# Windowed attention in a six-layer pass: scores of two groups of windows in one call, one rotation operation, weight parts in two buffers, new instruction order

## The diff under test

`scores(n, T)` takes the place of two calls `scores(n, u)`. It writes two banks, one for each group, in eight tiles of 64 rows by 32 columns of the array; the mask is brought in by eight products of 64 by 32 instead of one of 128 by 128 for each bank. The second group's heads are swapped within each pair in the score bank, and `values` reads them back so. The rotation is one DVE operation of 128x1024 outputs that reads the bank by a broadcast, and POOL's addition swaps the halves as it reads. `w_hi` and `w_lo` have two buffers, and one of six chunks is split in each of six of a layer's eight steps. PSUM banks are given by tables, so a bank serves several stages, most semaphores are split by buffer, `DEEP` is 5 instead of 4, and the order on all engines is another.

```diff
-DEEP = 4
-QK_BANK, V_BANK = (2, 0, 1, 2, 0, 2, 0, 2), (1, 0, 1, 1)
+DEEP = 5
+SPLIT_FROM = 1
+QK_BANK, T_BANK = (2, 5, 0, 2, 1, 3, 2, 3), (4, 1, 4, 1, 3, 4, 5, 0)
+V_BANK, P_BANK, O_BANK = (5, 2, 5, 2), (0, 0, 4, 1), (4, 0, 4, 0)
+S_BANK, W_BANK, H_BANK = (6, 7), (5, 5), (3, 3, 1)
+XIN_BANK, N_BANK, D_BANK = 4, 1, 2
...
-        w_hi = sb("w_hi", QKV, F32R)
-        w_lo = sb("w_lo", QKV, F32R)
+        w_hi = sb("w_hi", 2 * QKV, F32R)
+        w_lo = sb("w_lo", 2 * QKV, F32R)
...
-            def next_lo(n, c):
-
-                if n % SEQS == SEQS - 1 and n < STEPS - 1:
-                    split_lo(layer(n) + 1, c)
+            def next_lo(n):
+
+                c = n % SEQS - SPLIT_FROM
+                if 0 <= c < WCH and layer(n) < DEPTH - 1:
+                    split_lo(layer(n) + 1, c)
...
             def add(n, i):
...
-                g.tensor_tensor(rot[:, i * CH:(i + 1) * CH], t1[:, b:b + CH], t2[:, b:b + CH], ALU.add)\
-                 .then_inc(s_add, 1)
+                g.tensor_tensor(rot[:, i * CH:(i + 1) * CH].rearrange(halves, z=2, c=HD),
+                                parts[:, b:b + CH].rearrange(halves, z=2, c=HD),
+                                parts[:, b + CH:b + 2 * CH].rearrange(halves, z=2, c=HD)[:, :, ::-1, :], ALU.add)\
+                 .then_inc(s_add[i % 2], 1)
...
             def rotate(n, i):
...
-                d.tensor_tensor(heads(t1[:, b:b + CH]), heads(src),
-                                table(n, kind, T).unsqueeze(1).to_broadcast([P, CHH, DH]), ALU.mult)
...
-                d.tensor_tensor(t2[:, b:b + CH].rearrange(halves, z=2, c=HD),
-                                src.rearrange(halves, z=2, c=HD)[:, :, ::-1, :],
-                                signed.unsqueeze(1).to_broadcast([P, CHH, 2, HD]), ALU.mult).then_inc(s_rot, 1)
+                d.tensor_tensor(parts[:, b:b + 2 * CH].rearrange("p (w h c) -> p w h c", w=2, c=DH),
+                                heads(bank[QK_BANK[i]][:, :]).unsqueeze(1).to_broadcast([P, 2, CHH, DH]),
+                                rt5[:, layer(n), z, :, T, :].unsqueeze(2).to_broadcast([P, 2, CHH, DH]), ALU.mult)\
+                 .then_inc(s_rot[i % 2], 1)
...
-            def scores(n, u):
-                T, al = u // 2, 1 - u % 2
...
-                mm(pS[:, :], identh[:, :],
-                   mask[:, first * 128:first * 128 + 128].unsqueeze(1).to_broadcast([P, PAIRS // 2, 128]),
-                   stop=False)
+            def scores(n, T):
...
+                for odd in range(2):
+                    for hh in range(2):
+                        for b in range(2):
+                            first = 128 * int(T == 0 and b == 1)
+                            r, o = 64 * hh, 64 * odd + 32 * (hh ^ b)
+                            mm(bank[S_BANK[b]][o:o + WIN, :], identh[r:r + DH, r:r + WIN],
+                               mask[r:r + DH, first:first + 128].unsqueeze(1).to_broadcast([DH, PAIRS // 2, 128]),
+                               stop=False)
                 for half in range(PAIRS // 2):
                     for s in range(2):
-                        w = 4 * T + al + 2 * s
                         c = half * 128 + s * 64
                         for odd in range(2):
                             pair = 2 * half + odd
-                            for hh in range(2):
-                                r, o = 64 * hh, 64 * odd + 32 * hh
-                                last = mm(pS[o:o + WIN, c:c + 64],
...
+                            for b in range(2):
+                                w = 4 * T + 1 - b + 2 * s
+                                for hh in range(2):
+                                    r, o = 64 * hh, 64 * odd + 32 * (hh ^ b)
+                                    last = mm(bank[S_BANK[b]][o:o + WIN, c:c + 64],
+                                              qt3[r:r + DH, pair, WIN * w:WIN * w + WIN],
+                                              kt3[r:r + DH, pair, WIN * w:WIN * w + 64],
+                                              start=False, stop=half == PAIRS // 2 - 1)
-                last.then_inc(s_s, 1)
+                last.then_inc(s_s[T], 1)
```

More of the change, by code:

```diff
@@ L61, in nth, with upto, done @@
     return max(0, n * per + e)
+def upto(per, n, i):
+    return max(0, n * (per // 2) + i // 2 + 1)
+def done(n):
+    return max(0, n + 1)
 def live(n):
@@ L182, in program @@
         s_xl = sem("s_xl")
-        s_qk = sem("s_qk")
+        s_qk = sems("s_qk", 8)
         s_vp = sems("s_vp", 4)
[L185 to L194, removed]
+        s_sq = sems("s_sq", 2)
+        s_rot = sems("s_rot", 2)
+        s_n2 = sems("s_n2", 2)
+        s_add = sems("s_add", 2)
+        s_n2c = sems("s_n2c", TILES)
+        s_log = sems("s_log", TILES)
+        s_root = sems("s_root", TILES)
+        s_half = sems("s_half", TILES)
+        s_newton = sems("s_newton", TILES)
+        s_rn = sems("s_rn", TILES)
         s_sc = sems("s_sc", 8)
@@ L199, in program @@
         s_vb = sems("s_vb", TILES)
[L200 to L212, removed]
+        s_s = sems("s_s", TILES)
+        s_max = sems("s_max", 2)
+        s_sub = sems("s_sub", 2)
+        s_exp = sems("s_exp", 2)
+        s_sum = sems("s_sum", 2)
+        s_rec = sems("s_rec", 2)
+        s_p = sems("s_p", 2)
+        s_pt = sems("s_pt", 2)
+        s_pte = sems("s_pte", 2)
+        s_av = sems("s_av", 2)
+        s_ot = sems("s_ot", 4)
+        s_wo = sems("s_wo", TILES)
+        s_mid = sems("s_mid", TILES)
         s_xs = sems("s_xs", 2)
@@ L254, in heads @@
             return a.rearrange("p (h c) -> p h c", c=DH)
-        def table(n, kind, T):
-            off = layer(n) * (4 * TILES * DH) + (kind * TILES + T) * DH
-            return rtab[:, off:off + DH]
+        rt5 = rtab[:, :].rearrange("p (l z w t c) -> p l z w t c", l=DEPTH, z=2, w=2, t=TILES)
         def over(a, k, w):
@@ L293, in _, with weights @@
                   .then_inc(s_const, 16)
-            def weights(l):
+            def weights(l, part):
                 p = l % 2
[L297 to L301, removed]
+                if part == 0:
+                    sp.wait_ge(s_w, max(0, l - 1) * 16 * WLOADS)
+                    sp.dma_start(w_o[:, p * PAIRS * P:(p + 1) * PAIRS * P].rearrange("p (a c) -> p a c", a=PAIRS),
+                                 Wo[l * INNER:(l + 1) * INNER, :].rearrange("(a p) c -> p a c", p=P)).then_inc(s_w, 16)
+                elif part == 1:
+                    sp.dma_start(w_1[:, p * 2 * HID:(p + 1) * 2 * HID], W1[l * P:(l + 1) * P, :]).then_inc(s_w, 16)
+                elif part < 5:
+                    j = part - 2
                     rows = width(j)
@@ L305, in weights @@
                       .then_inc(s_w, 16)
-                o = (p * HCH + HCH - 1) * P
-                sp.dma_start(w_2[HLAST:HLAST + 1, o:o + P], b2[l:l + 1, :]).then_inc(s_w, 16)
+                else:
+                    o = (p * HCH + HCH - 1) * P
+                    sp.dma_start(w_2[HLAST:HLAST + 1, o:o + P], b2[l:l + 1, :]).then_inc(s_w, 16)
             def qkv_weights(l):
-                for c in range(WCH):
-                    sp.wait_ge(s_wl[c], l)
+                sp.wait_ge(s_wl, l * WCH)
                 sp.dma_start(w_new[:, :], Wqkv[l * P:(l + 1) * P, :]).then_inc(s_wq, 16)
@@ L319, in _ @@
                                  allow_slow_non_contiguous=True).then_inc(s_const, 16)
-            weights(0)
-            weights(1)
+            for l in range(2):
+                for part in range(WLOADS):
+                    weights(l, part)
             qkv_weights(1)
@@ L360, in later_weights, with later_qkv @@
             def later_weights(n):
-                if n % SEQS == 0 and 0 < n // SEQS < DEPTH - 1:
-                    l = n // SEQS + 1
+                l, k = n // SEQS + 1, n % SEQS
+                if n < SEQS or l >= DEPTH:
+                    return
+                if k == 0:
                     sp.wait_ge(s_xready, n)
-                    weights(l)
+                if k < 3:
+                    weights(l, 2 * k)
+                    weights(l, 2 * k + 1)
+            def later_qkv(n):
+                l, k = n // SEQS + 2, n % SEQS
+                if k == SEQS - 1 and l < DEPTH:
                     qkv_weights(l)
@@ L370, in iteration @@
             def iteration(n):
+                if live(n):
+                    load_x(n)
+                if live(n - 2):
+                    copy_v1(n - 2)
+                if live(n - 3):
+                    load_xs(n - 3)
+                if live(n - 1):
+                    copy_v0(n - 1)
                 if live(n - 5):
                     later_weights(n - 5)
[L373 to L380, removed]
+                if live(n - 2):
+                    later_qkv(n - 2)
             for n in range(STEPS + DEEP):
@@ L414, in _ @@
             sc = scales[:, :].rearrange("p (z l c) -> p z l c", z=2, l=DEPTH)
-            for z in range(2):
+            for k in range(4):
                 for T in range(TILES):
```

(255 more changed lines are left out.)

574 lines of the change are left out of this document (206 added, 368 removed).

## What the kernel has to compute

```python
def attn_layer(x, Wqkv, qs, ksc, Wo):
    q, k, v = jnp.split(x @ Wqkv, 3, -1)          # 16 heads of 64 each
    q, k = l2norm(q) * qs, l2norm(k) * ksc
    q = q * cos * scale + rotate_half(q) * sin * scale
    k = k * cos * inv + rotate_half(k) * sin * inv
    out = local_attention(q, k, v)                # windows of 32, keys of this and the previous window
    return out @ Wo

def ffn_layer(x, g, bln, W1, b1, W2, b2):
    hg = layernorm(x) * g + bln
    a, gate = jnp.split(hg @ W1 + b1, 2, -1)
    return a * gelu(gate) @ W2 + b2

for i in range(6):
    x = attn_layer(shift_tokens(x), ...) + x
    x = ffn_layer(shift_tokens(x), ...) + x
```

## Baseline

| | before |
|---|---|
| time, median of 3 (lowest to highest) | 1684.72 us (1682.6 to 1685.66) |
| span of the profiled execution | 1679.6 us |
| PE busy | 1604.1 us (96%) |
| DVE busy | 1329.0 us (79%) |
| ACT busy | 1302.3 us (78%) |
| POOL busy | 1245.4 us (74%) |
| chain that ended last, PE's share | 84% |

### Its profile

The page is one execution under the profiler, slowest core; times in us unless marked ns, Lnnn a source line. Parts: engine busy times, 40 slices in busy tenths (PEclk is TensorE's granted clock), DMA queues, the critical chain, the costliest instruction groups (busy, mean ns, idle before and its releaser), DMA issues.

```text
span 1679.6 us, 65463 instructions
## 1 busy us (share of the span) xinstructions
PE 1604.1 (96%) x25744; PEld 1334.2 (79%) x25744; DVE 1329.0 (79%) x2750; ACT 1302.3 (78%) x2550; POOL 1245.4 (74%) x1213
## 2 busy tenths in 40 slices
PE   3789999999999999999999999999999999999995
PEld 2668888888888888788788888888888888888884
DVE  5678788878878887888888788878878887887862
ACT  2567888887788888788888788888878888788774
POOL 3378777877777887777878777887877787787761
PEclk9989999999999999999999999999999999999998
DMA  5111211111321111312111311211221111112111
GB/s 140 45 27 31 59 31 30 46 44 31 93 59 31 30 45 45 93 30 58 32 31 43 110 31 30 57 33 31 79 73 31 30 47 44 30 38 52 30 47 35
DMA packets 90059, 79.78 MB, mean 48 GB/s; under 512 B 65562, under 2 KB 76830, under 8 KB 88990
## 3 DMA queue, kind: packets, MB, share of 16 engines
q1 hardware_dynamic: 89758, 75.60, 17.2%
HBM read 17.91 MB, written 1.05 MB: 11 GB/s over the span
## 4 chain that ended last, share of the span: by engine, by line
PE 84%; DVE 4%; issue 3%; ACT 3%; POOL 2%; SPq 2%; DMA 2%; ACTq 0%; DVEq 0%; POOLq 0%
PE bank L1045 68%; PE bank L1154 9%; PE bank L1184 5%; DMA xin<-x_tok 1%; POOL rot L449 1%; PE bank L1216 1%; POOL w_lo L429 1%; PE bank L1125 1%; DVE t L876 1%; SPq L318 1%; DVE t L872 0%; ACT es L651 0%; DVE x_tok L799 0%; SPq L290 0%; POOL rot L440 0%
## 5 line engine op out<-in xcount | busy, mean ns | idle before, releaser
L440 POOL TENSOR_TENSOR rot<-t 128x512 f32<-128x512 f32 x384 | 488.6, 1278 | 110.7 <-DVE t L876 110.7
L449 POOL TENSOR_TENSOR rot<-rot,rnorm 128x512 f32<-128x512 f32 x384 | 394.9, 1044 | 82.7 <-DVE rnorm L902 82.5
L1045 PE MATMUL bank<-w_hi,x_hi 128*128 128x512 f32 x576 | 278.7, 484 | 9.6 <-DVE t L876 8.1
L455 POOL TENSOR_TENSOR es<-es,r 128x512 f32<-128x512 f32 x192 | 200.4, 1044 | 101.2 <-DVE r L926 96.6
L659 ACT ACTIVATE pz<-bank 64x512 f32<-64x512 f32 x384 | 225.5, 587 | 58.3 <-PE bank L1184 53.6
L876 DVE TENSOR_TENSOR t<-bank,rtab 128x512 f32<-128x512 f32 x384 | 261.2, 680 | 0.0
L885 DVE TENSOR_REDUCE n<-sq 128x8 f32<-128x512 f32 x384 | 256.4, 671 | 5.7 <-ACT sq L598 5.2
L872 DVE TENSOR_TENSOR t<-bank,rtab 128x512 f32<-128x512 f32 x384 | 260.3, 678 | 0.0
L598 ACT ACTIVATE sq<-bank 128x512 f32<-128x512 f32 x384 | 227.0, 591 | 24.4 <-PE bank L1045 20.7
L1154 PE MATMUL bank<-ident,rot 128*128 128x128 f32 x1536 | 234.9, 276 | 7.9 <-POOL rot L449 5.1
L1045 PE MATMUL bank<-w_hi,x_lo 128*128 128x512 f32 x576 | 229.3, 398 | 0.0
(11 more groups left out here) (88 smaller groups left out, 2795.2 us busy)
## 6 DMA issues: line engine op xcount, KB each, us to landing
vb<-v SPq DMA_DIRECT2D x96, 384.0 KB, 3.6
w_new<-in_Wqkv SPq DMA_DIRECT2D x6, 1536.0 KB, 8.4
vb<-v SPq DMA_DIRECT2D x48, 128.0 KB
w_o<-in_Wo SPq DMA_DIRECT2D x6, 512.0 KB
xin<-x_tok SPq DMA_DIRECT2D x48, 64.0 KB, 2.1
xs<-x_tok SPq DMA_DIRECT2D x48, 64.0 KB, 2.3
xin<-x_tok SPq DMA_DIRECT2D x48, 56.0 KB, 3.0
xs<-x_tok SPq DMA_DIRECT2D x48, 56.0 KB, 2.9
```

Source lines behind the costliest of these rows:

```text
L440: g.tensor_tensor(rot[:, i * CH:(i + 1) * CH], t1[:, b:b + CH], t2[:, b:b + CH], ALU.add)\
L449: g.tensor_tensor(c, c, over(r, CHH, DH), ALU.mult).then_inc(s_sc[i], 1)
L455: g.tensor_tensor(e, e, over(r8[:, (u % 2) * PAIRS:(u % 2 + 1) * PAIRS], PAIRS, DH), ALU.mult)\
L1045: return t.matmul(o, l, r, start=start, stop=stop, skip_group_check=True)
```

## On the chip

Faster: a run takes 2.6% less time than it did.

| | before | after |
|---|---|---|
| time, median | 1685.19 us | 1642.2 us |
| ratio, 95% interval | | 0.9738 (0.9719 to 0.9756) |
| span of the profiled execution | 1679.6 us | 1638.9 us |
| PE busy | 96% | 92% |
| DVE busy | 79% | 83% |

The kernel is 43 us faster, where 120 us were forecast. Three rows of the page after say where to look: total busy time and count, the chain, and, in the list of costly groups, PE's score products with the idle time ahead of them (the last two columns).

The account below looks back on a forecast made before the run. The prediction took PE to bound the kernel, busy for all 32.60 us of a plain stretch. From 1684.7 us it took 127 (scores and mask) and 18 (splits) and added 25 (bubbles): 1565 us, range 1530 to 1640.

Parts of the forecast that it names:

- Eight tiles side by side, two groups for the price of one, 2.04 us per step: PE's score products: with eight distinct tiles, two groups cost about what one costs, 2.04 us less per step.
- by issue: Likeliest miss, in PE's scores: issue keeps eight tiles from overlapping more than four did; time near 1640 us.
- The mask, 0.6 us per step: PE's mask products: from four times 0.32 us to two times 0.35 us, 0.6 us less per step.
- Splits spread over a layer, 18 us: POOL at layer changes: spreading splits returns 3 to 4 us per layer, about 18 us for five changes.
- The rotation, about 0.05 us per product pair: DVE's joined rotation saves little: nearly 1.15 us, against two operations starting 0.59 us apart.
- Bubbles of 0.5 us per step, by DVE's load: New idle time on PE, with DVE at 89% instead of 82%: 0.5 us per step, 25 us in all.
- A few us for the deeper pipeline: Cost of the deeper pipeline over the whole kernel: a few us more.

## Review

### Why the prediction was wrong

Forecast were 1565 us with a range of 1530 to 1640 us; measured were 1642.2 us against 1685.2 us. The direction was right, the gain a third of the forecast.

**The main cause of the outcome.** PE bounds the kernel, and its masks and score products took 5.37 us per step before and take 4.51 us now, 41 us over 48 steps. That is nearly as much as the whole gain of 43 us; the other terms about cancel. It could have been 102 us (4 x (0.31 + 1.03) us down to 2 x (0.23 + 1.39) us), but half of the score calls run into gaps of up to 1.9 us in the steady part, in which PE waits for no semaphore but for its next instructions. With each call cut in two and other PE work put between, the kernel took 1603.2 us. Beside that, a second pair of table loads per step on ACT holds up PE by way of the rotation (24.4 us of waits); with one pair less it took 1597.7 us, and with both edits 1578.7 us.

**Eight tiles side by side, two groups for the price of one, 2.04 us per step: this step failed.** The forecast took 1.02 us for 64 passes as the rate of a tile. It was partly a fixed cost: 128 passes in one call take 1.79 us on four tiles in turn and 1.39 us on eight. So the work came down by 1.34 us and not by 2.04 us per step. And the forecast didn't ask whether instructions come fast enough: 128 passes with their weight loads are 256 instructions in 1.39 us, 5.4 ns each, where before it was 8 ns. The gaps took back 1.27 us per step, which leaves the products at 4.05 us against 4.12 us. The forecast did name "by issue" as the likeliest miss, with 1640 us; but it thought of tiles that don't overlap at all, while they do and PE then starves. That 1642.2 us were measured is luck in part: the forecast's own 25 us of bubbles are not in its 1640 us and did come.

That the gaps are waits for PE's instructions is borne out by the same trace, without a run of its own. The queue of kind "instruction" moved 3.51 MB in 214 packets, 16.4 KB each:

```profile
q8 instruction: 214, 3.51, 0.9%
```

If a packet holds 256 instructions of 64 bytes, 214 of them are 54784, and PE has 52640 matmuls and weight loads, which leaves 45 per step for waits and all the rest of its program. There are 47 gaps between score passes, and in each of them PE went on 1.2 to 1.6 us after one of these packets had landed, 1.4 us in the median, whether the gap was short or long. In the longest step the packet was under way from 602.91 to 603.84 us, and PE went on at 605.35 us. The traces of the kernel with four tiles in turn and of the one with one pair of loads less have the same range of 1.2 to 1.6 us for their 42 and 47 gaps. Between a packet's start and PE's next pass lay 2.3 to 2.9 us, and a burst of 256 instructions is over in 1.39 us.

The place of the gaps fits blocks of 256 as well. Between 905 and 1005 us they stood 0, 29, 53, 8 and 32 passes from the end of their calls, with two clean calls between the third and the fourth, and elsewhere too the place moves on by 24 passes and by 29 or 30, about 54 passes or 108 instructions in a step. A step has 1096 matmuls and loads; with 36 waits and the like it would be four blocks of 256 and 108 more. All gaps fall in the second half of a call or right behind it. The Trainium skill says in "Runtime: NRT & Kernel Launch", section "Instruction fetch mechanics", that the memory is refilled in blocks of 16 KiB, 256 instructions, and that the cost of crossing a block is mostly hidden. The packet size agrees; in these bursts the cost is not hidden, with 45 us of idle PE. Why a packet isn't asked for earlier stays open.

**The mask, 0.6 us per step: too small, and right in kind.** Eight small masks take 0.23 us; four times 0.31 us became two times 0.23 us, 0.79 us per step.

**Splits spread over a layer, 18 us: right in kind, too large.** Not tested alone. Before, the two steps around a change of layer took 34.0 and 32.9 us, beside 32.3 us for a plain one: 2.3 us per change and not 3 to 4 us, 11 us for five changes. With the score calls cut in two and one pair of loads left out, the same two places have 30.4 to 30.9 us beside 30.4 us, so some 10 us came back.

**The rotation, about 0.05 us per product pair: right.** 1.14 us against 1.18 us. Its worth was small, as said.

**Bubbles of 0.5 us per step, by DVE's load: right size, wrong cause.** PE waits 17.4 us for the rotation in 34.5 steps, 0.5 us per step. But DVE sat idle for the square, and the square was late because of the loads on ACT. The forecast weighed DVE at 89% and left ACT out. The new order on ACT has two pairs of table loads per step where there was one, and ACT is busy for 28.48 us in a step instead of 26.54 us. That the second pair mostly hides in the kernel before and costs more in the changed one is shown from both sides: put into the kernel before it cost 11 us, and taken from the changed kernel it gave 44.5 us. The Trainium skill, "ScalarE: Activation LUTs", section "What ACT_TABLE_LOAD costs", gives 1283 ns for a load, which the trace has too, and 2.66 us with a drain, which doesn't show as idle time here: a load begins 0.01 us after the operation ahead of it has ended, and the next one starts 0.02 us after the load.

**A few us for the deeper pipeline: small, as said.** The end is 15.5 us longer, and the second step begins 16.6 us sooner after the first, so the two about cancel.

### What to carry to other kernels

When a change makes one engine's work denser, ask two things more than how long the work takes: whether instructions can be supplied at that rate, and which engine is next. Put long PE operations between bursts of short ones; here that alone was worth 39 us. The cut has a price, 0.5 us in a step that PE bounds, so it pays only where gaps are. Count table switches in a new order of ACT's work: a second pair, 2.57 us per step or 123 us in all, cost 11 us in steps of 32.3 us and 44.5 us once PE needed only about 30 us.

### What the runs showed of the hardware

256 PE instructions in 1.39 us outran their supply in about half of the calls, with gaps of up to 2.0 us that ended 1.2 to 1.6 us after an instruction packet had landed; 128 in 0.78 us, with about 1.0 us of large products behind them, did so rarely (8.5 us of such idle time in place of 45.2 us). Eight tiles of 64x32 finish 128 passes in 1.39 us and four in 1.79 us, a gain of 22% for twice the tiles.

In the longest step the gap of 1.92 us was followed by a half clock. Windows of the kernel after, clock in the third column from the end:

```profile
605.30:606.30 1.00, 0.95 (x7) 0.72 (x7) 0.61 (x2) 0.00 (x0) 1.00 (x2) 0.88 0.91 234
606.30:607.30 1.00, 1.00 (x5) 0.65 (x4) 0.78 (x3) 0.10 (x1) 1.00 (x2) 0.50 0.50 176
607.30:608.30 1.00, 1.00 (x6) 0.90 (x5) 0.18 (x1) 0.98 (x2) 1.00 (x2) 0.50 0.00 0
608.30:609.30 1.00, 1.00 (x4) 0.81 (x3) 1.00 (x3) 0.99 (x2) 1.00 (x2) 0.50 0.08 16
609.30:610.30 1.00, 1.00 (x10) 1.00 (x10) 0.23 (x1) 0.96 (x3) 1.00 (x2) 0.91 0.00 0
```

PE ran at 0.50 of its full clock, its lower level of 1.2 GHz, for about 3.4 us, and the four products of the hidden layer behind the gap took 1.37 us instead of 0.93 us. Gaps of 1.63 us at 380 us and 1.49 us at 987 us left the clock at 1.00. So a starved burst can cost more than its gap.
